# Query transposes behind the third gate or the first second product, in a two-layer decoder kernel

### What does this kernel compute?

```python
scores = jnp.einsum('bnhd,bmhd->bhnm', q, k) / jnp.sqrt(jnp.float32(Dh))   # A; alike in B and E
att_t = jax.nn.softmax(scores_t, axis=-1)
...
h = jax.nn.gelu(jnp.einsum('td,edf->tef', xt, w1), approximate=False) * jnp.einsum('td,edf->tef', xt, v1)
y = jnp.einsum('tef,efd->ted', h, w2)
```

### What does the change do?

TensorE's queue in each step: the third gate, or the first second product of a unit whose values run alone, comes ahead of the query transposes and of the misc product, instead of behind them. A step has one of the two at most. No other queue changes.

```diff
                 if g: scores(g, 0)
                 if last: back_lin(c)
                 if v: back_oT(v)
+                expert_gate(gates, 2)
+                expert_out_product(alone, 0)
                 if h: queries_T(h, g)
                 misc_product(t, 0)
-                expert_gate(gates, 2)
-                expert_out_product(alone, 0)
                 if f: front_xT(f, g, h)
                 if v and not first: back_yT(v)
                 if last: back_yT(c)
```

### Where does the old version spend its time?

The page is one execution under the profiler, slowest core; times in us unless marked ns, Lnnn a source line. Parts: engine busy times, 40 slices in busy tenths (PEclk is TensorE's granted clock), DMA queues, the critical chain, the costliest instruction groups (busy, mean ns, idle before and its releaser), DMA issues. The chain is left out here.

```text
span 1606.6 us, 35841 instructions
## 1 busy us (share of the span) xinstructions
PE 1324.0 (82%) x13578; PEld 912.1 (57%) x13578; DVE 1056.8 (66%) x2600; ACT 774.7 (48%) x1427; POOL 672.1 (42%) x1211
## 2 busy tenths in 40 slices
PE   3868989989988987899878987898878988997674
PEld 1545556656655664566556664566556666665452
DVE  3565566686558775876768775877668766556353
ACT  1423455645545455555555555555455555434131
POOL 3543322432452346433653346333553544343521
PEclk9765599999979999999999999999899998898555
DMA  5100000100000100010000100010000000100000
GB/s 138 44 8 7 8 2 14 33 1 14 1 8 2 33 7 8 8 33 8 1 8 8 33 7 8 8 33 8 1 1 14 20 1 8 26 1 23 10 8 7
DMA packets 43290, 24.64 MB, mean 15 GB/s; under 512 B 23408, under 2 KB 42992, under 8 KB 43120
## 3 DMA queue, kind: packets, MB, share of 16 engines
q1 hardware_dynamic: 40704, 21.43, 5.0%
q10 hardware_dynamic: 2416, 0.91, 0.2%
HBM read 20.24 MB, written 2.10 MB: 14 GB/s over the span
## 5 line engine op out<-in xcount | busy, mean ns | idle before, releaser
L915 ACT ACTIVATE P<-pR 120x512 f32<-120x512 f32 (+1 forms) x384 | 208.4, 595 | 255.8 <-PE pR L601 255.3
L706 PE MATMUL pY<-w,ffn_buf 128*128 128x128 f32 (+1 forms) x1536 | 215.0, 284 | 16.5 <-DVE ffn_buf L1436 16.3
L1282 DVE TENSOR_REDUCE smax<-sc 128x8 f32<-128x960 f32 (+1 forms) x192 | 224.9, 1171 | 4.1 <-DVE dcol L1465 0.4
L1106 POOL TENSOR_TENSOR rstd<-ve,half 128x1 f32<-128x1 f32 x96 | 54.4, 567 | 407.8 <-DVE ve L1360 407.8
L1272 DVE TENSOR_TENSOR sc<-pR,mask 128x480 f32<-128x480 f32 x256 | 155.7, 650 | 90.3 <-PE pR L570 57.3
L706 PEld LDWEIGHTS pY<-w,ffn_buf 128*128 128x128 f32 (+1 forms) x1536 | 191.7, 194 | 30.0 <-issue 22.0
L1045 POOL TENSOR_SCALAR split<-qk 128x128 f16<-128x128 f32 (+1 forms) x288 | 89.2, 334 | 225.9 <-ACT vaug L890 160.9
L1272 DVE TENSOR_TENSOR sc<-pR,causal 128x512 f32<-128x512 f32 x128 | 82.1, 683 | 88.6 <-PE pR L570 51.3
L900 ACT ACTIVATE splitT<-pM 128x1024 f16<-128x1024 f16 x96 | 98.6, 1027 | 79.5 <-PE pM L541 79.0
L615 PE MATMUL pO<-P,vaug 120*32 120x128 f32 (+1 forms) x3072 | 119.9, 304 | 4.6 <-ACT P L915 4.3
L907 ACT ACTIVATE qT<-pM 128x512 f16<-128x512 f16 x96 | 57.3, 597 | 135.6 <-PE pM L581 135.6
(11 more groups left out here) (263 smaller groups left out, 2934.2 us busy)
## 6 DMA issues: line engine op xcount, KB each, us to landing
mask_twice<-in_mask SPq DMA_DIRECT2D x32, 120.0 KB, 3.1
x0T<-in_xT SPq DMA_DIRECT2D x8, 256.0 KB, 2.7
x<-in_x SPq DMA_DIRECT2D x8, 256.0 KB, 2.8
out<-yout SPq DMA_DIRECT2D x8, 256.0 KB, 2.3
ctxBT<-in_ctxT SPq DMA_DIRECT2D x8, 240.0 KB, 2.7
ctxET<-in_ctxT SPq DMA_DIRECT2D x8, 240.0 KB, 3.3
mask<-in_mask SPq DMA_DIRECT2D x8, 240.0 KB, 2.9
ffn_buf<-in_w SPq DMA_DIRECT2D x1, 1408.0 KB, 7.5
```

The source lines that it names most:

```text
L706: last = pe.matmul(pY[:, 128 * b:128 * b + 128], Hh[0:m, c % 4, 128 * b:128 * b + 128], w2[0:m, e, q, :], start=(q == 0 and b == 0), stop= ...
L915: act.activation(P[0:mw(st), j, :, :], bank_of("T", k, j)[0:mw(st), :].rearrange("p (g c) -> p g c", g=NQ), ACT.Exp).then_inc(s_exp, 1)
L1282: dve.tensor_reduce(smax[:, u % 2, js, :], sc[:, js, :, 0:mw(st)], AX.X, ALU.max).then_inc(s_max, 1)
```

### How long did it take before?

| | before |
|---|---|
| time, median of 3 runs | 1600.43 us (1589.12 to 1601.9) |
| the profiled execution: time, span | 1608.39 us, 1606.6 us |
| TensorE matmuls (PE) busy | 1324.0 us, 82% |
| VectorE (DVE) busy | 1056.8 us, 66% |
| ScalarE (ACT) busy | 774.7 us, 48% |
| GpSimd (POOL) busy | 672.1 us, 42% |
| granted TensorE clock, mean | 0.891 of full |

### Did it help?

Change in run time: +1.7%.

The changed kernel takes 1627.57 us (median of 4 runs, 1625.06 to 1628.97). Beside it the kernel before takes 1601.16 us (1589.12 to 1611.61). The ratio is 1.0166, with a 95% interval of 1.0093 to 1.0239: 26.4 us slower.

What follows compares the result with a forecast made beforehand. The prediction took TensorE's in-order queue, busy 82% of the span, as the bound; 1600 + 14 us of new waits - 6 us of credit gave 1608 us. It forecast 1607 us, 1588 to 1628 us 8 times in 10.

Steps and rivals of the forecast that it cites:

- The sum of 1608 us: Whole kernel: 1600 us before, plus 14 us of new waits, minus 6 us of credited shift wait.
- a new wait of 0.65 to 0.9 us, about 20 steps pay 0.7 us in full, 14 us: Behind the query transposes, front_xT waits for ScalarE's eviction in an emptied gap; 56 steps lack a filler, adding 14 us.
- still fills the gap: Between query transposes and front_xT: about 25 changed steps keep a misc product there, so were not charged the delay.
- 18.8 us of wait for the shift can go, 6 us of it arrive: Ahead of the query transposes: 13 waits for GpSimd's shift, 18.8 us, are removable; 6 us credited, yo waits lengthening instead.
- The rival, that the removed stalls come back whole and the new gaps fall into waits for yo (1585 us): Shift waits ahead of transposes: all 18.8 us return against 3 us cost, about 1585 us; faster by over 1% given 0.13.

### Why was the prediction right in its range and too low in its likeliest time?

The forecast was 1607 us, 1588 to 1628, most likely within 1% of before. The kernel took 1627.57 us against 1601.16, 1.66% slower. The range held it by 0.43 us, which is luck: two of its four executions took more than 1628 us. The likeliest class did not hold. The sum of 1608 us was 19.6 us short: 6 us of that are a credit that did not arrive, and most of the rest had no term in the sum.

**Main cause of the outcome.** TensorE's transpose of the next input must wait until ScalarE has evicted the transposed queries from the same PSUM bank. From the start of the one to the start of the other it is 1.12 us in both orders. Before the change the third gate or a second product ran inside this gap; after it they run ahead of it, and TensorE idles 0.73 us in the gap. In the trace this wait grew from 6.9 us (10 times) to 36.8 us (55 times). With other work put into the gap by moving the input's transpose two places later, the changed order took 1609.16 us instead of 1627.57, and the wait fell to 1.9 us; the same edit to the old order left the time where it was (1599.87 against 1600.68 us). So 18 us by the medians, or 13 us by the ratios to the kernel before (1.0166 and 1.0083), of the 26.4 us hang on that gap being empty.

**The step "a new wait of 0.65 to 0.9 us, about 20 steps pay 0.7 us in full, 14 us": right in mechanism and near in size, in part by luck.** The trace has 45 more waits, 29.9 us: 0.73 us in most, also behind a moved second product, where 0.9 us was estimated. Not all of it reaches the end. Of the changed steps 23 became 0.36 to 0.65 us longer, 11.1 us together, which is close to the term. But ten of the 23 are steps that the prediction had set aside, because a misc product (of the router, the agent attention or the fp8 sublayer) "still fills the gap" there, about 25 in number. The program has 32 changed steps with a misc product there, and in 12 of them the misc product is a small one and leaves 0.42 us of wait. The vanishing in the wait for VectorE's yo did happen in steps like the one looked at, where that wait falls from 0.80 to 0.22 us; most steps with slots of cross attention alone have no such wait.

**The step "18.8 us of wait for the shift can go, 6 us of it arrive": the wait went, the gain did not.** 11.8 us of it are gone. Over half of that was in four steps with a wait of 2.35 us, here in steps with the same slots, first before, then after:

```profile
764.08 0.40 PE L581 MATMUL pM<-ident,split 128*128 128x128 f16 x4 [2.35 <-POOL split L1075]
...
765.26 0.27 PE L668 MATMUL pO<-ident,yo 128*128 128x128 f32 x1
```

```profile
587.27 0.40 PE L581 MATMUL pM<-ident,split 128*128 128x128 f16 x4 [0.67 <-POOL split L1075]
588.41 0.30 PE L668 MATMUL pO<-ident,yo 128*128 128x128 f32 x1 [0.73 <-ACT qT L907]
```

In both the transposes start 6.29 us into the step, when GpSimd's shift is there. The product now runs ahead of them, after 0.54 us of waiting for its own input, and no longer covers the eviction behind them, so the next matmul comes 1.14 us behind them instead of 1.18, and the step takes 14.37 us against 14.38. In four other steps the saving moved into the wait for yo: 1.11 and 2.24 us became 0.24 and 3.14 us, with yo bound to VectorE's wait for GpSimd. With the second product alone moved, which removes 11.0 us of the shift wait against 11.0 us of new wait, the kernel was 8.2 us slower, not even.

**The rival, that the removed stalls come back whole and the new gaps fall into waits for yo (1585 us), failed on both halves** by the same measurements.

**Left out of the sum: TensorE's clock.** Between the two profiled executions lie 20.0 us, and 5.5 us of them are longer busy time of TensorE on the same matmuls. With the gap covered in both orders 9.3 us still lay between them by the medians; between their traces lay 13.6 us, and TensorE was busy 15.9 us longer in the new order, so what is left in that pair is clock and not waiting. It lies mostly in four stretches of five steps. Each holds a step in which the second product, moved ahead, leaves one wait of about 3.1 us for yo. Over eight traces, 512-column matmuls right behind such a wait took 0.63 us, the lower of the two levels (1.2 GHz instead of 2.4 GHz), in 11 of 14 cases, and behind waits of 2.24 us or less in 3 of 18; otherwise they took 0.38 us. The four stretches took 7.0 us longer on the mean of four traces with the product ahead than of four with it behind. But in the trace of the whole change they took no longer than in that of before (318.2 and 318.3 us), with a mean granted clock of 0.94 to 0.98 in the stretches before and of 0.94 to 0.96 after. No run took this wait alone away, so its share of the 26.4 us stays open. The Trainium skill, "TensorE: Matmul & The Clock Gate", Part 1, states that the throttled clock is the default and that activity releases it; the 11 cases agree with that, with 0.38 us before and 0.63 us behind the longer wait, and the other three of the 14 kept 0.38 us.

The rest of the gap between 20.0 us in the traces and 26.4 us in the medians is that the profiled execution of before, at 1608.39 us, was slower than its median. Of the 20.0 us, 7.8 lie in three steps near the end whose code did not change. They can't be counted as a fixed part of the loss: a kernel with the new order only in the last six steps that have gates had the same 7.8 us in its trace, and was equal to before in time (ratio 1.0003, 0.9974 to 1.0031), and the kernel with only the gates moved, which has the same code as the whole change in those six steps, was 1.8 us longer there.

Giving the input's transpose columns of its own in the same bank, to drop the wait outright, was not measured: TensorE would write the bank while ScalarE reads it. The Trainium skill, "PSUM — Partial Sum Buffer", section "PSUM bank collisions raise a hardware error", states that this collides even at different columns; no run here shows it.

### What carries over to other kernels?

An instruction that stands between a producer and the eviction of its result is not in the way: it covers the eviction. Before moving it ahead, read the distance from the producer to the next user of the same bank (here 1.12 us), and charge the empty part in every kind of step, except where the very next wait is in the trace of that kind of step. Count an instruction that stays in the gap by its own length: a product of 4 columns left 0.42 of 0.73 us. Work pulled ahead of a wait gains nothing if the instruction behind the wait starts when it did before, and the work is then missing behind it.

### What did the runs show of the hardware that was not expected?

- The mean granted clock of one program moves from execution to execution, and the time with it. The old order with the later input transpose ran in 1594.12 us at a mean granted clock of 0.912 and in 1609.65 us at 0.894, 1% apart. The changed kernel's four runs had 0.889 to 0.892. The Trainium skill, "TensorE: Matmul & The Clock Gate", Part 1, says that the gate's window runs free of the kernel's start; the spread agrees with that, but no run shows that it is the reason.
- The same waits can be followed by either level. Behind 1.11 and 2.24 us of waiting the 512-column matmuls of one step took 0.38 us, and twelve steps later in the same trace, behind 1.12 and 2.24 us, they took 0.63 us. A single pair of steps from two traces therefore says little of what a wait does to the clock.
- The clock can stay low for long in steps whose code is the same. In the trace of after it is at half in the last four slices, where in the trace of before they read 8555. These are the transposes of step 99 (L581 and L511, with the same wait of 0.73 us ahead of L511), first after, then before:

```profile
1483.39 0.63 PE L581 MATMUL pM<-ident,split 128*128 128x128 f16 x4
1484.76 0.45 PE L511 MATMUL pM<-ident,xd 128*128 128x128 f32 x1 [0.73 <-issue]
```

```profile
1467.25 0.39 PE L581 MATMUL pM<-ident,split 128*128 128x128 f16 x4
1468.37 0.30 PE L511 MATMUL pM<-ident,xd 128*128 128x128 f32 x1 [0.73 <-issue]
```
